# Attention and expert kernel: order of the stack transfers, of k's low part and of the transposed scores

## The diff under test

Three orders are changed. The six stack transfers of a batch were q's high part twice, q's low part, k's high part twice, k's low part; now they are q's high part twice, k's high part twice, q's low part, k's low part. On VectorE the low part of k now comes before the low part of the context's group 1 and the logits. On TensorE the transposed scores of group 1 come before the output products of the batch before.

```diff
--- before.py
+++ after.py
@@ -328,17 +328,26 @@
                 sp.dma_start(region_w[:, buf * WE:(buf + 1) * WE],
                              wffn[bass.ds(c, 1)].rearrange("a p n -> (a p) n")).then_inc(w_in[buf], 16)
 
-            def stack(which, dst, b, q):
-
-                high_done, low_done, places = ((q_hi, q_st, (0, 2, 1)), (k_hi, k_st, (0, 1, 2)))[which]
-                for place, part in zip(places, (HI, HI, LO)):
-                    sp.wait_ge(low_done if part == LO else high_done, b + 1)
-                    sp.dma_start(dst[HD * place:HD * (place + 1), :, :].rearrange("p (a m) t -> p a (m t)", m=HG),
+            def stack(which, part, slots, b, q):
+
+                dst = (q_stack, k_stack)[which][q]
+                for slot in slots:
+                    sp.dma_start(dst[HD * slot:HD * (slot + 1), :, :].rearrange("p (a m) t -> p a (m t)", m=HG),
                                  qk_st[which][part][:, :, :].rearrange("p m t -> p (m t)"),
                                  ).then_inc(stack_in[q], 16)
 
-            stack(0, q_stack[0], 0, 0)
-            stack(1, k_stack[0], 0, 0)
+            def stacks(b, q):
+
+                sp.wait_ge(q_hi, b + 1)
+                stack(0, HI, (0, 2), b, q)
+                sp.wait_ge(k_hi, b + 1)
+                stack(1, HI, (0, 1), b, q)
+                sp.wait_ge(q_st, b + 1)
+                stack(0, LO, (1,), b, q)
+                sp.wait_ge(k_st, b + 1)
+                stack(1, LO, (2,), b, q)
+
+            stacks(0, 0)
 
             sp.wait_ge(aw_lo, 4)
             for buf in range(WC):
@@ -382,8 +391,7 @@
                     if begun(b * HG):
                         sp.wait_ge(t_mm, b * HG)
                     sp.sem_inc(stood_alone, 1)
-                    stack(0, q_stack[1 - q], b + 1, 1 - q)
-                    stack(1, k_stack[1 - q], b + 1, 1 - q)
+                    stacks(b + 1, 1 - q)
                     sp.wait_ge(wlo_done, b * WC + 1)
                     load_chunk(b * WC + 3, 0)
                     sp.wait_ge(wlo_done, b * WC + 2)
@@ -936,12 +944,12 @@
                     pe.wait_ge(max_done, b * HG + 2)
                     pe.wait_ge(shift_in[0], (b + 1) * 16)
                     scores_t(b, 0, q)
-                if has(b - 1) and not final(b):
-                    o_mul(b - 1)
                 if has(b):
                     pe.wait_ge(shift_in[1], (b + 1) * 16)
                     pe.wait_ge(exp_done, b * HG + 1)
                     scores_t(b, 1, q)
+                if has(b - 1) and not final(b):
+                    o_mul(b - 1)
                 if has(b + 1):
                     v_mul(b + 1)
 
@@ -1455,12 +1463,12 @@
                     context(b - 1, 1)
                 if has(b + 1):
                     qk_low(0, b + 1)
+                if has(b + 1):
+                    qk_low(1, b + 1)
                 if has(b - 1):
                     context_low(b - 1, 1)
                 if has(b - 2):
                     logit_out(b - 2)
-                if has(b + 1):
-                    qk_low(1, b + 1)
                 if has(b + 2):
                     row_stats(b + 2, st1, ln1_a)
                 if has(b - 1):
```

## The computation

```python
def _L0_xattn_ref(x, y, Wq, bq, Wk, bk, Wv, bv, Wo, bo):
    q = _heads(x @ Wq.T + bq)
    k = _heads(y @ Wk.T + bk)
    v = _heads(y @ Wv.T + bv)
    logits = jnp.einsum('bhqd,bhkd->bhqk', q, k) * scale
    causal = jnp.triu(jnp.full((Tq, Tk), -jnp.inf, jnp.float32), k=1)
    attn = jax.nn.softmax(logits + causal, axis=-1)
    ctx = jnp.einsum('bhqk,bhkd->bhqd', attn, v)
    return ctx.transpose(0, 2, 1, 3).reshape(x.shape[0], Tq, D) @ Wo.T + bo
...
x = x + jnp.tanh(g_xattn[0]) * _L0_xattn_ref(_layernorm(x, axis=-1), ctx_1024, ...)
# _moe: gout = xt @ Wg.T, top 2 of 8, h = silu(xt W1 + b1) * (xt W2 + b2), out = sum of gate * (h W3 + b3)
x = x + jnp.tanh(g_ffn[0]) * _L0_ffn_ref(_layernorm(x, axis=-1), ...)
```

## Where the time went without the edit

| | |
|---|---|
| median of 3 runs | 401.99 us (400.14 to 402.87) |
| the profiled execution | 400.67 us |
| its span | 398.8 us |
| mean granted TensorE clock | 0.934 |
| TensorE matmul busy | 314.6 us (79%) |
| VectorE busy | 277.8 us (70%) |
| ScalarE busy | 205.6 us (52%) |
| GpSimd busy | 211.6 us (53%) |

### One profiled run, no edit

How to read it: one execution, slowest core, us unless ns; L and a number is a source line. 1 busy time by engine, 2 the same in 40 slices (tenths; PEclk the granted TensorE clock), 3 DMA queues, 4 the chain that set the end, 5 groups by cost and what they waited for, 6 DMA issues and landing times. The chain is left out here.

```text
span 398.8 us, 8861 instructions
## 1 busy us (share of the span) xinstructions
PE 314.6 (79%) x2892; PEld 218.2 (55%) x2892; DVE 277.8 (70%) x603; ACT 205.6 (52%) x336; POOL 211.6 (53%) x164
## 2 busy tenths in 40 slices
PE   1676978887887976415799998999999999999720
PEld 0454656675755754203466665666666666666410
DVE  3563889797989968497696779876666666666510
ACT  3257579686796976303255464354444544444310
POOL 6044749575675854118244554566655555655331
PEclk9969899899999999855999999999999999999975
DMA  7957264846665584931123333333433223233300
GB/s 245 269 189 167 100 198 135 198 143 178 173 185 160 194 202 139 366 120 54 44 79 66 56 55 55 56 56 53 62 62 58 30 56 56 45 53 49 36 4 0
DMA packets 29253, 44.35 MB, mean 111 GB/s; under 512 B 6592, under 2 KB 23104, under 8 KB 28832
## 3 DMA queue, kind: packets, MB, share of 16 engines
q1 hardware_dynamic: 21728, 34.38, 28.9%
q0 software_dynamic: 7488, 9.48, 14.8%
HBM read 29.06 MB, written 9.37 MB: 96 GB/s over the span
## 5 line engine op out<-in xcount | busy, mean ns | idle before, releaser
L724 POOL DMA_INDIRECT out<-y_out,scatter_rows x39 | 62.5, 1601 | 73.8 <-DMA out<-y_out,scatter_rows 31.9
L771 PE MATMUL ps<-ffn_w_hi,xn 128*128 x312 | 99.8, 382 | 1.0 <-ACT xn L583 1.0
L771 PE MATMUL ps<-ffn_w_hi,region_w 128*128 x312 | 58.7, 276 | 2.9 <-DVE region_w L1520 2.9
L771 PE MATMUL ps<-ffn_w_lo,xn 128*128 x156 | 59.6, 382 | 0.0
L643 POOL TENSOR_TENSOR ffn_w_lo<-region_w,ffn_w_hi 128x1024 f16<-128x1024 f32 (+1 forms) x24 | 51.6, 2154 | 11.2 <-ACT region_w L446 11.1
L714 POOL DMA_INDIRECT region_x<-token_rows,gather_rows x39 | 42.2, 1082 | 27.4 <-DVE gather_rows L1437 10.2
L1507 DVE SCALAR_TENSOR_TENSOR region_w<-ps,region_a 128x512 f32<-128x512 f32 x78 | 50.2, 686 | 0.0
L771 PEld LDWEIGHTS ps<-ffn_w_hi,xn 128*128 128x128 f16 x312 | 30.8, 99 | 34.6 <-issue 2.3
L577 ACT ACTIVATE region_w<-ps 128x512 f16<-128x512 f32 x39 | 23.2, 595 | 48.9 <-PE ps L1012 48.9
L589 ACT ACTIVATE y_out<-region_w,slot_gate 128x256 f32<-128x256 f32 x39 | 19.8, 507 | 48.5 <-DVE region_w L1525 38.5
L771 PE MATMUL ps<-ffn_w_lo,region_w 128*128 x156 | 43.1, 276 | 0.0
(11 more groups left out here) (167 smaller groups left out, 709.3 us busy)
## 6 DMA issues: line engine op xcount, KB each, us to landing
region_w<-in_wffn SPq DMA_DIRECT2D x24, 512.0 KB, 4.3
region_a<-region_q SPq DMA_DIRECT2D x48, 128.0 KB, 3.5
region_a<-in_bffn SPq DMA_DIRECT2D x2, 1920.0 KB, 9.1
region_a<-in_y SPq DMA_DIRECT2D x8, 256.0 KB, 3.7
out<-region_x SPq DMA_DIRECT2D x8, 256.0 KB, 4.8
token_rows<-x2h SPq DMA_DIRECT2D x8, 256.0 KB, 2.2
region_x<-in_x SPq DMA_DIRECT2D x1, 1792.0 KB, 11.3
region_a<-in_bffn SPq DMA_DIRECT2D x1, 1280.0 KB, 9.3
```

Source lines behind the costliest of these rows:

```text
L724: pool.indirect_dma_start(out_flat[0:known, :], bass.IndirectOffsetOnAxis(ap=idx_s[:, i:i + 1], axis=0), yo[q][:, :], None, bounds_check=k ...
L771: mm = pe.matmul(dst, left(a, k), right(c, k), start=(n == 0), stop=(n == 3 * kts - 1))
```

## Forecast, written ahead of the run

VectorE, almost without gaps, was taken as the bound, not TensorE. Six steps' moved output products at 1.5 us each (2.0 less slack) add 9 us, other parts little: 411 us, range 404.5 to 416.

## Timing with the edit

The changed kernel takes 418.5 us (median of 4 runs, 416.7 to 420.65) against 402.3 us (400.14 to 402.87, 4 runs) of the kernel before. The profiled execution took 417.01 us, its span is 415.1 us and its mean granted TensorE clock 0.905 (0.934 before).

A forecast was written before the change was run, and what follows sets the result against it.

The forecast's parts named there:

- No earlier scores: TensorE: group 1's transposed scores gain nothing by moving up; they wait for group 0's exponential (ends 126.41 us), already starting at 126.55.
- VectorE hands the delay on: VectorE: residual waits for output products; late to 129.2 us, less 0.43 us idle, it delays the next maxima by 2.0 us.
- The size of the delay: Six steps' moved output products: 2.0 us each, 12 us as upper estimate; 1.5 us each after slack, 9 us.
- The clock, put at nothing: TensorE's clock during the moved output products: the forecast had no term for a lower clock, so no cost.
- The order: Output products behind the transposed scores on TensorE: start 2.4 us later, costing 1.5 us in each of six steps, 9 us.
- The transfers bring nothing: Stack transfers, 0.61 us each to issue: all queue behind 125.1 us, the last going out some 0.4 us later.
- k's low part brings little: VectorE: k's low part ahead of the context's low part wins nothing; the context gets later, but hidden.

## Review

### Why the prediction was wrong in size, and right in direction

The change makes the kernel slower, as forecast, but by 16.6 us (4.15%) and not by 9: 418.5 us lies outside the range of 404.5 to 416 us. The step that failed is the size of the delay: the sum took the moved products at full clock and put nothing for a lower one, and the clock then fell in five of six steps, which accounts for 4 to 6 us.

**The main cause is the place of the output products.** With that one part of the change alone the kernel took 418.59 us against 400.12 us before. With the products put back and the other two parts kept it took 406.95 us.

**No earlier scores (right).** The claim was that the transposed scores of group 1 gain nothing by standing first, since they wait for the exponential of group 0. In the changed kernel an exponential ends at 113.27 us and the scores begin at 113.41, after 1.71 us in which TensorE does nothing. That idle time used to hold the products.

**VectorE hands the delay on (right).** The claim was that the residual waits for the products, and everything behind it in VectorE's order is late with it, down to the next row maxima. The residual's wait grew from 2.0 to 19.9 us in six steps, and the maxima follow 4.0 us behind it with no idle time, where before they had 0.4 to 1.5 us of slack in these steps. TensorE and the transfers ceased to set the start of the step. This is read from the trace; the run with VectorE's normalization moved ahead of the residual (417.81 us) could not confirm it, as the moved work won nothing.

**The size of the delay (the step that failed).** The sum took the products at the speed that they had before, called 2.0 us a step an upper estimate, and went down to 1.5 us for slack elsewhere. The clock made 2.0 us no upper bound:

- The clock, put at nothing (the term that failed). In the wait that the change opens, TensorE is idle for 1.7 to 3.4 us, and in five of six steps the granted clock then falls to one half (1.2 GHz) for about 3 us, under the scores and products that VectorE waits for. From the end of the exponential to the residual it takes 2.88 us in the one step whose clock stays up and 3.9 to 4.4 us in the other five, 6.9 us more together. With the wait filled by 11 matmuls whose results are not used, the clock stayed up in this stretch of all six steps, and the loss against the kernel before fell from 16.6 to 10.3 us. The same filling in the kernel before saves 2 us, outside these six steps. So 4 to 6 us of the loss go to the clock in the new order, with an uncertainty of some 4 us from the run times; the six steps of the traces, 4.6 us shorter with the filling, agree. The Trainium skill, page "TensorE: Matmul & The Clock Gate", section "What's actually happening", says that "the default state is throttled, and activity releases the throttle"; this trace agrees, with 1.00 up to the end of the wait at 113.41 us, 0.50 from 115 to 118 us and 1.00 again from 119 us on, while TensorE is busy.
- The order, near by luck in part. What is left, 10.3 us or 1.7 us a step, can be followed over the six steps in the kernel with the filled wait: from the end of the exponential to the residual 18.0 us instead of 4.6 (13.4 more), from there to the next maxima 23.8 us instead of 30.0 (6.2 less, the slack), and from the maxima to the end of the exponential 75.7 us instead of 72.6 (3.1 more, where VectorE's low part of the context took 9.6 us instead of 5.4, see the last section). So the late products less the slack cost 7.2 us, under the 9 us of the forecast, and 3.1 us for which the forecast had no term brought the sum near it. With this loss the time would have stood inside the range.

**The transfers bring nothing (right).** With the new order of the six transfers alone the kernel took 403.06 us against 402.09 us, ratio 1.0030 (0.9994 to 1.0065). The forecast that the last transfer goes out some 0.4 us later was borne out in the step where k's high part comes late: the six took 5.70 us from first to last instead of 5.23.

**k's low part brings little (only right beside the other part).** The claim was that it wins nothing and delays the context, hidden. It does win nothing: VectorE now idles 0.45 to 0.52 us for k's high part, which the context's low part used to fill. But the delay is hidden only because the products are late anyway. With the products back in their place and k's low part still ahead, 406.95 us against 400.12 us is left, a ratio of 1.0141 (1.0069 to 1.0214). The transfers account for 2.6 us of it at most, so the rest is put down to the new place of k's low part. The trace shows how: it makes the products wait for the context's low part and the logits until 110.44 us, 0.56 us after the exponential's end, and four of the six steps then have a mean granted clock of 0.91. The part was not run by itself, so this share is not shown. The costs don't add: the products alone cost as much as all three parts together.

### What to carry to other kernels

Work that stands in front of a wait may be filling it. Before moving it behind, look at when the wait ends and who needs the moved result: here the consumer was the engine without gaps, and the producer lost its filling. A gap opened on TensorE ahead of a short burst on the critical path has to be priced with the burst at half the clock as well, here 1.0 to 1.5 us a step on a stretch of 2.9 us. And an engine that has just become the bottleneck waits in small latencies too; here, taking work out from between them won nothing.

### What was not expected of the hardware

**The clock falls after a short gap.** 1.71 us of idle time of TensorE, followed by 1.1 us of scores at full clock, was enough in one step for a clock of 0.50 through the products; in another step with 1.71 us the clock stayed up. In the kernel before TensorE waited up to 2.1 us ahead of the products (at 125.21 us), and the mean clock of four of the six steps is 1.00, that one's among them; in the step with 0.91 it fell to 0.50 from 77 to 80 us, behind a wait of 1.71 us for the stack transfers. So the length of the gap alone doesn't decide it, and these runs don't tell what does.

Three of the six steps before, as stretches from maxima to maxima (length, then busy time and instructions of TensorE's matmuls, its weight loads, VectorE, ScalarE and GpSimd, then TensorE's granted clock, DMA share and GB/s):

```profile
76.74:95.87 19.13, 16.12 (x202) 12.28 (x205) 15.46 (x31) 14.44 (x23) 12.93 (x10) 0.91 0.54 155
95.87:113.29 17.42, 14.74 (x202) 11.40 (x205) 15.60 (x31) 13.73 (x21) 12.29 (x10) 1.00 0.70 193
113.29:131.34 18.05, 14.71 (x202) 11.34 (x205) 16.88 (x31) 13.72 (x21) 12.58 (x9) 1.00 0.56 170
```

and three of the changed kernel, whose six have 0.91 or 0.92 but for the one of 18.37 us, which keeps its clock:

```profile
61.82:80.19 18.37, 13.96 (x183) 11.17 (x190) 15.50 (x33) 14.55 (x21) 12.71 (x9) 1.00 0.63 171
101.77:121.17 19.40, 15.80 (x191) 12.29 (x198) 15.50 (x31) 14.55 (x21) 12.60 (x9) 0.91 0.59 162
121.17:142.68 21.51, 16.48 (x210) 12.54 (x202) 16.78 (x32) 14.43 (x21) 12.62 (x9) 0.92 0.49 146
```

**One operation of VectorE is at times held while GpSimd runs.** The steps of 21.5 us differ from that of 19.4 us mostly by their first part, 13.1 instead of 11.5 us, in which the low part of the context takes 2.3 us instead of 0.4. In the changed kernel's step from 121.17:

```profile
128.93 2.13 POOL L651 TENSOR_TENSOR ffn_w_lo<-region_w,ffn_w_hi 128x1024 f32 x1 [0.15 <-ACT region_w L454]
129.02 2.32 DVE L1156 SCALAR_TENSOR_TENSOR ctx_lo<-ctx,bias_cols,ctx_hi 128x256 f16<-128x256 f32 x1
```

VectorE starts 0.09 us after GpSimd and ends 0.28 us after it. In one step of the kernel before, both start within 0.01 us, the same operation of VectorE takes 0.39 us, and it is GpSimd's that takes longer:

```profile
103.80 2.39 POOL L643 TENSOR_TENSOR ffn_w_lo<-region_w,ffn_w_hi 128x1024 f32 x1 [0.99 <-ACT region_w L446]
103.81 0.39 DVE L1148 SCALAR_TENSOR_TENSOR ctx_lo<-ctx,bias_cols,ctx_hi 128x256 f16<-128x256 f32 x1
```

The Trainium skill, page "SBUF — State Buffer", section "SBUF: two separate sides", calls the shared pair of ports an exclusive lock that goes to whichever starts first, a VectorE operation with two SBUF inputs or a GpSimd operation that reads SBUF. The rows of the changed kernel agree, with GpSimd first by 0.09 us and VectorE held. Those of the kernel before agree in that only one of the two is held up, but their starts, GpSimd's first by 0.01 us, are too close to tell which came first. In the six steps this operation, on the path to the exponential, takes 8.8 us in the changed kernel and 5.4 us before, where one step has the long form too (2.32 us at 121.15). With the transfers alone changed it took 8.3 us and the kernel was no slower beyond the noise. So these 3.4 us depend on how the two engines meet and not on the moved products alone.
